# Three causal attentions: maxima pieces and peak rows taken earlier in each turn, future exponentials blanked by a select on GpSimd

**Profiler page.** How to read it: one execution, slowest core, us unless ns; L and a number is a source line. 1 busy time by engine, 2 the same in 40 slices (tenths; PEclk the granted TensorE clock), 3 DMA queues, 4 the chain that set the end, 5 groups by cost and what they waited for, 6 DMA issues and landing times. The chain is left out here.

```text
span 7094.9 us, 213811 instructions
## 1 busy us (share of the span) xinstructions
PE 6087.0 (86%) x80192; PEld 3598.2 (51%) x80192; DVE 5451.4 (77%) x9914; ACT 4048.9 (57%) x8862; POOL 2458.7 (35%) x1545
## 2 busy tenths in 40 slices
PE   6888688988888888888898889679999678888898
PEld 3333355655555665555565566434444333334555
DVE  6565699999999999999999999875555565554444
ACT  3444477777777777777777777563443334443221
POOL 1000266666666666666666666400000100000000
PEclk8888799999999999999999999889999878888999
DMA  2000122222222222222222222142222110000000
GB/s 70 27 27 27 35 62 56 59 71 59 57 68 62 58 58 72 58 59 69 60 60 63 67 58 61 33 160 72 54 71 55 44 49 26 28 27 28 1 0 12
DMA packets 326501, 370.09 MB, mean 52 GB/s; under 512 B 80208, under 2 KB 219600, under 8 KB 325584
## 3 DMA queue, kind: packets, MB, share of 16 engines
q1 hardware_dynamic: 325584, 357.87, 19.7%
HBM read 115.64 MB, written 39.85 MB: 22 GB/s over the span
## 5 line engine op out<-in xcount | busy, mean ns | idle before, releaser
L1588 POOL TENSOR_TENSOR rot_local<-raw_local,tab_local 128x512 f32<-128x512 f32 x768 | 1288.0, 1701 | 110.7 <-ACT raw_local L1790 96.7
L1629 PE MATMUL pA_local<-wqkv_local,xsT_local 128*128 128x512 f32 x2304 | 1196.0, 615 | 60.8 <-issue 34.4
L1596 POOL TENSOR_TENSOR qk_local<-qk_local,inv_local 128x1024 f32<-128x1024 f32 x384 | 733.9, 1911 | 1089.9 <-DVE inv_local L1952 892.4
L1913 DVE TENSOR_TENSOR qk_local<-raw_local,tab_local 128x512 f32<-128x512 f32 x768 | 1036.6, 1369 | 4.1 <-ACT raw_local L1790 4.1
L1830 ACT ACTIVATE pr_local<-pS_local,mx_local 128x64 f32<-128x64 f32 x3072 | 650.4, 368 | 69.2 <-DVE mx_local L1964 69.1
L1790 ACT ACTIVATE raw_local<-pA_local 128x512 f32<-128x512 f32 x768 | 461.1, 646 | 367.2 <-PE pA_local L1629 352.1
L1958 DVE TENSOR_TENSOR qk_local<-qk_local,rot_local 128x1024 f32<-128x1024 f32 x384 | 657.0, 1711 | 5.9
L832 DVE TENSOR_REDUCE peaks_low_rank<-ring_low_rank 128x1 f32<-128x512 f32 (+3 forms) x608 | 399.8, 663 | 324.4 <-PE ring_low_rank L717 209.1
L920 ACT ACTIVATE prob_low_rank<-s_low_rank 128x1024 f32<-128x1024 f32 (+3 forms) x384 | 311.0, 811 | 485.4 <-PE s_low_rank L770 267.1
L832 DVE TENSOR_REDUCE peaks_rope<-ring_rope 128x1 f32<-128x512 f32 (+3 forms) x608 | 376.5, 659 | 259.5 <-PE ring_rope L717 213.0
L832 DVE TENSOR_REDUCE peaks_mha<-ring_mha 128x1 f32<-128x512 f32 (+3 forms) x608 | 376.6, 659 | 259.2 <-PE ring_mha L717 212.5
(11 more groups left out here) (404 smaller groups left out, 12532.1 us busy)
## 6 DMA issues: line engine op xcount, KB each, us to landing
v_local<-vt_local SPq DMA_DIRECT2D x3072, 64.0 KB
scratch_low<-split_low_rank SPq DMA_DIRECT2D x64, 384.0 KB, 2.6
k_low_rank<-scratch_low SPq DMA_DIRECT2D x128, 128.0 KB
q_low_rank<-scratch_low SPq DMA_DIRECT2D x32, 384.0 KB
k_mha<-scratch_mha SPq DMA_DIRECT2D x96, 96.0 KB
wqkv_local<-in_local_wqkv SPq DMA_DIRECT2D x36, 256.0 KB, 3.4
k_rope<-scratch_mha SPq DMA_DIRECT2D x96, 96.0 KB
q_low_rank<-scratch_low SPq DMA_DIRECT2D x32, 256.0 KB
```

What stands on the lines that cost most here:

```text
L1588: ins_ = pool.tensor_tensor(ro[:, :, m * half:(m + 1) * half], rw[:, :, (1 - m) * half:(2 - m) * half], sine, ALU.mult)
L1596: pool.tensor_tensor(part, part, inv[:, m, :].unsqueeze(2).broadcast_to([P, H, DH]), ALU.mult).then_inc(scaled[m].sem, 1)
L1629: pe.matmul(bank_of(now, "p", j)[:], xsT[a.s % 4][:, 0:P], wqkv[:, j * CW:(j + 1) * CW], start=True, stop=True) \
L1913: dve.tensor_tensor(qk[a.s % 2][:, j, :].rearrange("p (h d) -> p h d", d=DH), raw[:, j, :].rearrange("p (h d) -> p h d", d=DH), table, ALU ...
```

**Starting point.**

- time, median of 3 runs: 7089.53 us (7087.12 to 7101.81)
- profiled execution: time / span: 7096.55 / 7094.9 us
- mean granted TensorE clock: 0.937
- TensorE busy: 6087.0 us, 86%
- VectorE busy: 5451.4 us, 77%
- ScalarE busy: 4048.9 us, 57%
- GpSimd busy: 2458.7 us, 35%
- DMA engines, queue q1: 19.7%
- mha attention, first to last score step: 107.4 to 785.3 us
- low_rank attention: 4802.7 to 5577.4 us
- rope attention: 5760.1 to 6437.8 us

**Task.**

```python
q = jnp.einsum('bsd,hdk->bhsk', embeddings, Wq) + bq[None, :, None, :]
k = jnp.einsum('bsd,hdk->bhsk', embeddings, Wk) + bk[None, :, None, :]
v = jnp.einsum('bsd,hdk->bhsk', embeddings, Wv) + bv[None, :, None, :]
scores = jnp.einsum('bhqk,bhsk->bhqs', q, k) / jnp.sqrt(jnp.float32(dk))
causal_mask = jnp.triu(jnp.ones((s, s), dtype=bool), k=1)
scores = jnp.where(causal_mask, jnp.float32(-1000000000.0), scores)
weights = jax.nn.softmax(scores, axis=-1)
ctx = jnp.einsum('bhqs,bhsk->bhqk', weights, v)
...
# low_rank: logits = A1 * A2 * SCALE, then the same causal softmax
# rope: q and k turned by cos and sin, then the same causal softmax
x = x + _layernorm(_L0_attn_ref(_layernorm(x, axis=-1), ...), axis=-1)
x = x + _layernorm(_L0_ffn_ref(_layernorm(x, axis=-1), ...), axis=-1)
x = x + _layernorm(_L1_attn_ref(_layernorm(x, axis=-1), ...), axis=-1)
x = x + _layernorm(_L1_ffn_ref(_layernorm(x, axis=-1), ...), axis=-1)
```

**Modification.** All far pieces of a turn are now done in the turn before, and their order is laid out anew: near pieces of the next turn at steps 2 to 7, far pieces at steps 9 to 24. The far peak rows of a turn are transposed at its very start instead of at step 5; the near ones at step 9 of the turn before instead of step 14. The near loads of q and k may start at step 16 of two turns ahead, where before near and far both waited for all steps of the turn before. The mask products of the scores are gone: GpSimd sets the future entries of each diagonal block of the exponentials to zero with one `affine_select` (128 x 2 x 128), preceded by a one-element product, and mix waits for it. The mask products of a piece with several heads become one product. The copies of the values are made within the turns.

```diff
--- before.py
+++ after.py
@@ -542,19 +542,20 @@
     near += [([(h, qt)], 0, (qt + 1) * P) for qt in (2, 3) for h in range(HG)]
     far = [([(h, CH + qt)], 0, CW) for qt in range(CH) for h in range(HG)]
     far += [([(h, CH + qt) for h, qt in segs], CW + k0, CW + k1) for segs, k0, k1 in near]
-    TAIL = 4
     FAR, NEAR = len(far), len(near)
     steps = [(qc, kt, hp) for qc in range(HALVES) for kt in range(CH * (qc + 1)) for hp in range(HG // 2)]
     NS = len(steps)
     LAST0 = 2 * CH - 1
-    OUT1, TURN1, OUT0, TURN0 = 4, 5, 12, 14
-    tail_at = {2: (FAR - TAIL, FAR - TAIL + 2), 3: (FAR - TAIL + 2, FAR)}
-    near_at = {s: (2 * (s - 7), min(2 * (s - 7) + 2, NEAR)) for s in range(7, 13)}
-    far_at = {13: (0, 1), 14: (1, 2)}
-    far_at.update({s: (2 * (s - 14), min(2 * (s - 14) + 2, FAR - TAIL)) for s in range(15, NS + 2)})
-    assert near_at[12][1] == NEAR and far_at[NS + 1][1] == FAR - TAIL
-    LEAD, PER = NEAR + 1 + FAR - TAIL, NEAR + FAR + 4
-    FAR_PEAKS, NEAR_PEAKS = LEAD + TAIL, LEAD + TAIL + 1 + NEAR + 3
+    OUT1, NEG0, TURN0, OUT0, FAR0, NEG1 = 4, 8, 9, 12, 9, NS
+    near_at = {s: range(2 * (s - 2), min(2 * (s - 2) + 2, NEAR)) for s in range(2, 8)}
+    far_at, j = {}, 0
+    for s in range(FAR0, NS + 1):
+        m = 2 if FAR - j > NS + 1 - s else 1
+        far_at[s] = range(j, j + m)
+        j += m
+    assert j == FAR
+    LEAD, PER = NEAR + 1 + FAR, NEAR + FAR + 4
+    NEAR_PEAKS = LEAD + NEAR + 1 + len(far_at[FAR0])
     RING = 3
     assert PER % RING == 0
     with ExitStack() as st_:
@@ -572,6 +573,7 @@
         npk = [sb(f"npk{n}", [P, 2, HH], BF16) for n in range(2)]
         npkT = [sb(f"npkT{n}", [2 * HH, P], BF16) for n in range(2)]
         prob = [sb(f"prob{n}", [P, 2, CW]) for n in range(4)]
+        turn_mark = sb("turn_mark", [1, 4 * CH])
         outT = [sb(f"outT{n}", [P, CW]) for n in range(2)]
         rec = [sb(f"rec{n}", [P, CH, HG]) for n in range(HALVES)]
         ring = [ps(f"ring{n}", [P, CW]) for n in range(RING)]
@@ -591,6 +593,8 @@
         negated = [c.new_signal(f"negated{half}", 1) for half in range(2)]
         s_ready = c.new_signal("s_ready", NS)
         exped = c.new_signal("exped", NS)
+        CUTS = [s for s, (qc, kt, hp) in enumerate(steps) if kt >= qc * CH]
+        cut = c.new_signal("future_cut", len(CUTS))
         pv = c.new_signal("pv_done", NS)
         o_copied = c.new_signal("o_copied", HALVES)
         rchain = c.new_signal("rec_chain", HALVES)
@@ -628,10 +632,9 @@
 
             def load(n, w):
 
-                if not (isinstance(n, int) and n <= 1):
-
-                    sp.wait_ge(s_ready.sem, s_ready.at(n - 1, 0))
                 for half, here in ((0, near_in[w]), (1, far_in[w])):
+                    if not (isinstance(n, int) and n <= 1):
+                        sp.wait_ge(s_ready.sem, s_ready.at(n - 1, 0) if half else s_ready.at(n - 2, 4 * CH))
                     cols = slice(half * CW, (half + 1) * CW)
                     for op, dst in ((0, q[w]), (1, k[w])):
                         for r in range(passes):
@@ -643,7 +646,7 @@
 
             def peak_rows(n, w, idx, half):
                 if half:
-                    sp.wait_ge(taken.sem, taken.at(n, FAR_PEAKS + 1))
+                    sp.wait_ge(taken.sem, taken.at(n, LEAD + 1 if isinstance(n, int) and n == 0 else LEAD))
                 elif isinstance(n, int) and n == 0:
                     sp.wait_ge(taken.sem, taken.at(0, NEAR + 1))
                 else:
@@ -682,18 +685,39 @@
                 pool.memset(v[w][:], 0.0).then_inc(ones_set.sem, 1)
             pool.wait_ge(ones_set.sem, ones_base + 4)
 
-            def pad_values(b, g, fresh):
-                n = b * NG + g
+            def pad_values(n, w, fresh):
                 if not fresh:
                     pool.wait_ge(pv.sem, pv.at(n - 1, 0))
-                pool.tensor_copy(v[g % 2][:].rearrange("p t (h c) -> p t h c", c=VC)[:, :, :, 0:9],
-                                 c.vk[:, bass.ds(b * TB, TB), g * HG:(g + 1) * HG, :]).then_inc(v_in.sem, 1)
-
-            for g in range(NG):
-                pad_values(0, g, g < 2)
-            with pool.Fori(1, B) as b:
-                for g in range(NG):
-                    pad_values(b, g, False)
+                pool.tensor_copy(v[w][:].rearrange("p t (h c) -> p t h c", c=VC)[:, :, :, 0:9],
+                                 c.vk[:, bass.ds(n // NG * TB, TB), bass.ds(n % NG * HG, HG), :]).then_inc(v_in.sem, 1)
+
+            def cut_future(n, s):
+                qc, kt, hp = steps[s]
+                if s not in CUTS:
+                    return
+                off = kt * P - qc * CW
+                part = prob[s % 4][:, :, off:off + P]
+                pool.wait_ge(exped.sem, exped.at(n, s + 1))
+                pool.tensor_tensor(turn_mark[:, CUTS.index(s):CUTS.index(s) + 1], c.one[0:1, 0:1], c.one[0:1, 0:1], ALU.mult)
+                pool.affine_select(out=part, in_=part, compare_op=ALU.is_ge, fill=0.0, base=0, pattern=[[0, 2], [1, P]],
+                                   channel_multiplier=-1).then_inc(cut.sem, 1)
+
+            def ahead():
+                pad_values(0, 0, True)
+                pad_values(1, 1, True)
+                cut_future(0, 0)
+                cut_future(0, 1)
+
+            def body(n, w, idx, first, more):
+                for s in range(2, NS):
+                    cut_future(n, s)
+                    if s == LAST0 + 1 and more and not first:
+                        pad_values(n + 1, 1 - w, False)
+                if more:
+                    cut_future(n + 1, 0)
+                    cut_future(n + 1, 1)
+
+            turns(pool, ahead, body)
 
         @block.tensor
         def _(pe):
@@ -707,14 +731,18 @@
             def piece(n, place, w, segs, k0, k1):
                 dst = free_place(n, place)
                 wide = k1 - k0
+                diag = k1 == (segs[0][1] + 1) * P
+                many = len(segs)
                 for m, (h, qt) in enumerate(segs):
-                    diag = k1 == (qt + 1) * P
                     out = dst[:, m * wide:(m + 1) * wide]
                     for r in range(passes):
                         ins_ = pe.matmul(out, q[w][0:rows, r, qt // CH, h, qt % CH * P:(qt % CH + 1) * P],
-                                         k[w][0:rows, r, k0 // CW, h, k0 % CW:k0 % CW + wide], start=r == 0, stop=r == passes - 1 and not diag)
-                    if diag:
-                        ins_ = pe.matmul(out[:, wide - P:wide], c.identb[:], c.mask_k[:], start=False, stop=True)
+                                         k[w][0:rows, r, k0 // CW, h, k0 % CW:k0 % CW + wide], start=r == 0,
+                                         stop=r == passes - 1 and not diag, skip_group_check=many > 1)
+                if diag:
+                    ins_ = pe.matmul(dst[:, 0:many * wide].rearrange("p (a b) -> p a b", b=wide)[:, :, wide - P:wide], c.identb[:],
+                                     c.mask_k[:].unsqueeze(1).broadcast_to([P, many, P]), start=False, stop=True,
+                                     skip_group_check=many > 1)
                 ins_.then_inc(filled.sem, 1)
...
@@ -745,7 +773,7 @@
                 for j in range(NEAR):
                     near_piece(0, place, 0, 0, j)
                 turn_peaks(0, place, 0, 0)
-                for j in range(FAR - TAIL):
+                for j in range(FAR):
                     far_piece(0, place, 0, 0, j)
                 for s in range(2):
                     score(0, 0, 0, s)
@@ -756,7 +784,6 @@
                 if s == 0 or s == LAST0 + 1:
                     pe.wait_ge(peak_in[w][qc].sem, peak_in[w][qc].at(idx, 32))
                 off = max(kt * P - qc * CW, 0)
-                diag = kt >= qc * CH
                 for j in range(2):
                     if j == 0:
                         pe.wait_ge(exped.sem, exped.at(n, max(s - 1, 0)))
@@ -765,9 +792,7 @@
                         kr = rows + 2 if r == passes - 1 else rows
                         ins_ = pe.matmul(s2[s % 2][:, j, off:CW], k[w][0:kr, r, kt // CH, h, kt % CH * P:(kt % CH + 1) * P],
                                          q[w][0:kr, r, qc, h, off:CW], start=r == 0,
-                                         stop=r == passes - 1 and not diag)
-                    if diag:
-                        ins_ = pe.matmul(s2[s % 2][:, j, off:off + P], c.identb[:], c.mask_q[:], start=False, stop=True)
+                                         stop=r == passes - 1)
                     if j == 1:
                         ins_.then_inc(s_ready.sem, 1)
                     if between:
@@ -775,8 +800,11 @@
 
             def mix(n, w, s):
 
-                pe.wait_ge(exped.sem, exped.at(n, s + 2))
                 qc, kt, _ = steps[s]
+                if s in CUTS:
+                    pe.wait_ge(cut.sem, cut.at(n, CUTS.index(s) + 2))
+                else:
+                    pe.wait_ge(exped.sem, exped.at(n, s + 2))
                 off = max(kt * P - qc * CW, 0)
```

(51 more changed lines are left out.)

**Estimate beforehand.** VectorE was to become the floor at 24.5 us a turn, turns near 31.5, with low_rank bound by TensorE. 7090 less 349 (mha and rope) and 83 (low_rank) gives 6658 us; predicted 6655, range 6560 to 6790.

**Outcome.** Run time went down by 6.2%.

The changed kernel takes 6656.91 us (median of 4 runs, 6654.21 to 6658.01) against 7091.58 us: ratio 0.9385, 95% interval 0.9368 to 0.9401. That is 435 us less.

What follows compares the result with a forecast made beforehand.

Steps and rivals of the forecast that it cites:

- The hole closes, 5.9 us a turn: In mha and rope, TensorE's 5.88 us wait for the far peak rows ahead of step 8 disappears every turn.
- The clock comes back: Behind step 8 in mha and rope, 10.8 us at clock 0.50 shrink to some 6.3, saving 4.5 us a turn.
- Masks 3.2 us a turn: In each attention, 32 score mask products a turn cost 99 ns per weight load, 3.2 us a turn.
- The select gives back 2.4 us a turn: Mix waits 0.2 to 0.4 us for GpSimd's select at each of 8 mixes, losing 2.4 us a turn.
- VectorE becomes the floor, at 31.5 us a turn: VectorE's 24.5 us a turn becomes the floor; with pieces and score chain a turn is near 31.5, gaining 10.9.
- low_rank 83 us: TensorE-bound low_rank gains 5.2 us a turn: masks 3.7, hole and clock 2.5, less 1 for selects; 83 us.
- Nothing outside the attentions: The change acts only in the three attentions, 16 turns each; the sum has no term for the rest.
- The way to end slower: Each of 8 mixes waits 1.5 us more for the select, clock stays low: 7285 us; chance of slower 0.04.

**Why the prediction was right, and which of its terms were wrong.**

The main cause of the outcome is one place in the DMA queue. In the kernel before, the far peak rows stood behind 16 loads of the next turn; TensorE stood still ahead of step 8 (5.88 us in the turn shown, 82.5 us in the 16 turns of mha) and ran at half clock behind it, in mha and rope alike. Sending only the near loads ahead took the kernel from 7100 to 6768 us, 332 of the 435 us.

- **The hole closes, 5.9 us a turn: right.** The prediction took the wait of one turn for all 16. It holds for the 14 between the first and the last (5.5 to 6.1 us), but the first waits 0.7 us and the last 1.6, and the mean is 5.2. The time that TensorE waited for these rows in mha fell from 82.5 us in 16 turns to 0.6 us in the changed kernel. With only the near loads moved, the wait at step 8 of the turn shown was 0.82 us.
- **The clock comes back: right in kind, and near in size.** The prediction took 4.5 us a turn for the stretch at 1.2 GHz. With 24 products that count for nothing put into the hole, and the rows landing as late as before, the clock stayed up and mha and rope turns became 4.8 us shorter in the mean. That mean holds the first and the last turn, which only pay for the added products; a turn between them gained 5.9 us, as the low clock reached past step 11. Steps 8 to 11 took 5.36 us in place of 10.04. The Trainium skill, "TensorE: Matmul & The Clock Gate", section "HAM oscillation — how this bites in real kernels", describes this pattern, a wait for a DMA in every tile behind which TensorE starts slowly, and advises reordering the work so that TensorE doesn't stop for it; the runs agree, with 9.1 us a turn for the moved loads. The same page's "Terms" price throttled time at the half that the clock withholds: as an estimate 5.0 us for the 10.04 us, against 4.7 measured.
- **Masks 3.2 us a turn: about twice too large.** The prediction charged each of the 32 score mask products of a turn its 99 ns weight load. They cost 1.5 us a turn in mha and 1.75 in low_rank, measured by leaving them out: in the trace consecutive products start 0.06 us apart, so the loads overlap with the products before them.
- **The select gives back 2.4 us a turn: wrong, it gives back nothing.** It takes 396 ns, near the 455 ns of the copy that it was sized by, with 183 ns for the product ahead of it. But mix at step s reads exponentials of steps s-3 and s-2, and TensorE does the score products of step s, and pieces, in between; the select ends in their shadow. Without mask and select the attentions were 1.8 us shorter in all. That this error and the one before it largely cancel (net 0.8 us a turn predicted, 1.4 measured in mha) is luck.
- **VectorE becomes the floor, at 31.5 us a turn: the time near, the engine wrong.** The 31.5 us come from no sum: the prediction's own terms take 42.4 us a turn to 30.7, and VectorE's work is 24.5 of them. The turn takes 30.2 us, VectorE is busy 78% of the attention (377.10 of 483 us) and TensorE 98% (472.45). The gain was 12.2 us a turn, not 10.9.
- **low_rank 83 us: 69.5 measured.** Hole and clock gave 1.9 us a turn with the near loads moved (2.5 predicted), the score masks 1.75 (3.7 with the joined ones predicted), and the selects took nothing (1 predicted). The rest of the new order gave 0.7, for which the prediction had only the joined masks.
- **Nothing outside the attentions: wrong by 22 us.** The local blocks took 16.2 us more and the rest 6.2. So 391.5 us of gain in mha and rope where 349 were forecast, 69.5 where 83 were, and a loss of 22 that was not forecast meet at 438.6 us between the profiled spans, beside a forecast of 432. The total is closer than its terms.

Of the 12.2 us a turn in mha, 9.1 come from the near loads alone and 1.4 from the select in place of the products. The remaining 1.6 us belong to the pieces spread over the steps, the earlier far rows and the joined piece masks together. Part of it is the rest of the hole: with only the near loads moved TensorE still waited 15.1 us in 16 turns for the rows, and with the new order and the masks as products it did not wait for them at all. The changes behind the 1.6 us were not tried one by one.

The way to end slower that the prediction named, mix waiting 1.5 us for each select with the clock low, did not occur: mix waited 9.9 us in 16 turns of mha, and the clock in that attention is 0.99.

**What to carry to other kernels.**

When a small transfer that an engine waits for is issued on an in-order queue, count what stands ahead of it: here 16 loads, which held the queue for 14.0 us. Price a hole on TensorE at its length plus the half-clock stretch that follows it, where the trace shows one, read at both clocks from the trace, and test the second part by filling the hole with products that count for nothing. An operation added on another engine can cost next to nothing if the reader already lags by a step: 1.8 us in three attentions for a select of 396 ns on each diagonal block. A gain ahead of a fixed wait is mostly given back there until the wait is gone: in mha 0.1 us of 0.6 stayed ahead of step 8.

**What the hardware showed beyond that.**

The 16 loads of a turn held SyncE's queue from 494.54 to 508.54 us in this mha turn of the kernel before, and the far peak rows, copied out by VectorE at 503.57, were issued at 508.68:

```profile
494.54 4.13 SPq L641 DMA_DIRECT2D q_mha<-scratch_mha  x5
498.85 2.59 SPq L641 DMA_DIRECT2D k_mha<-scratch_mha  x3
501.66 4.11 SPq L641 DMA_DIRECT2D q_mha<-scratch_mha  x5
505.95 2.59 SPq L641 DMA_DIRECT2D k_mha<-scratch_mha  x3
```

The queue's own instruction for a load of k was busy 0.797 us in the median; peak rows of 4 KB landed 1.7 us after their issue:

```profile
L641 SPq DMA_DIRECT2D k_mha<-scratch_mha x96: 779/797/819, 81.7 to 727.9; - x96
...
q_mha<-npkT_mha SPq DMA_DIRECT2D x62, 4.0 KB, 1.7
```

That is why so little data (a DMA share of 0.09 in mha) made so late a transfer. The Trainium skill, "DMA: Bandwidth & Descriptors", section "Anatomy of one DMA — SWDGE (gpsimd) path", gives about 2.0 us fixed for a DMA issued by GpSimd. These were issued by SyncE, for which the trace has 1.7 us.

A short hole did not always cost the clock. In this low_rank turn of the kernel before TensorE waited 1.52 us for its rows; the window that holds the wait and the one behind it show a granted clock of 1.00:

```profile
5214.49 0.60 PE L766 MATMUL s_low_rank<-q_low_rank,k_low_rank 96*128 96x512 bf16 x2 [1.52 <-DMA q_low_rank<-npkT_low_rank]
...
5206.00:5216.00 10.00, 8.48 (x88) 5.14 (x87) 4.37 (x11) 2.78 (x5) 0.00 (x0) 1.00 0.79 179
5216.00:5226.00 10.00, 10.00 (x66) 4.70 (x65) 6.21 (x13) 5.61 (x6) 0.00 (x0) 1.00 0.00 0
```

In the kernel with the filled hole, whose low_rank code is the same, TensorE stopped twice in step 2 of a turn, while the loads of the next turn ran at a DMA share of 0.91 to 0.96, and the clock went to 0.50. One turn later it waited 2.46 us for its rows ahead of step 8 (the last line), and that turn shows a clock of 1.00:

```profile
5011.11 0.82 PE L771 MATMUL s_low_rank<-q_low_rank,k_low_rank 96*128 96x384 bf16 x2 [3.28 <-issue]
5014.24 1.01 PE L714 MATMUL ring_low_rank<-k_low_rank,q_low_rank 96*128 96x512 bf16 x2 [2.21 <-issue]
...
5005.00:5010.00 5.00, 2.82 (x25) 1.27 (x22) 1.67 (x3) 2.45 (x3) 0.45 (x1) 0.98 0.96 245
5010.00:5015.00 5.00, 1.68 (x5) 0.68 (x6) 0.00 (x0) 0.00 (x0) 0.00 (x0) 0.50 0.91 244
...
5076.33 0.61 PE L771 MATMUL s_low_rank<-q_low_rank,k_low_rank 96*128 96x512 bf16 x2 [2.46 <-DMA q_low_rank<-npkT_low_rank]
```

Both waits in step 2 are put down to "issue", that is, to nothing that the profile shows. In low_rank the idle time so labelled ahead of the weight loads of scores and pieces was 60.6 us before and 103.2 us here; ahead of the products themselves it was nothing before and 36.1 us here (the two overlap in time). The program runs turns 1 to 14 two by two in a loop whose code for a turn begins with its step 2. All six slow turns (counted from 0 they are 3, 5 and so on to 13) are the first of their two and stop in step 2, for 5.1 to 7.1 us each, so these stops come right behind the loop's jump back. Whether they come from the supply of instructions beside the loads was not tried.

And stretches with the same code differ between programs: the six local blocks took from 4015.8 to 4053.1 us in the seven kernels, 0.9%, with the means of the same VectorE and GpSimd instructions shifting by a few per cent. By form, VectorE's product and GpSimd's product on the same data, of the kernel before and then of the changed kernel:

```profile
L1913 DVE TENSOR_TENSOR qk_local<-raw_local,tab_local 128x512 f32<-128x512 f32 x768 | 1036.6, 1369 | 4.1 <-ACT raw_local L1790 4.1
L1588 POOL TENSOR_TENSOR rot_local<-raw_local,tab_local 128x512 f32<-128x512 f32 x768 | 1288.0, 1701 | 110.7 <-ACT raw_local L1790 96.7 <-DVE tab_local L1892 12.2 <-issue 1.3
```

```profile
L1936 DVE TENSOR_TENSOR qk_local<-raw_local,tab_local 128x512 f32<-128x512 f32 x768 | 1059.9, 1399 | 3.2 <-ACT raw_local L1813 3.2
L1611 POOL TENSOR_TENSOR rot_local<-raw_local,tab_local 128x512 f32<-128x512 f32 x768 | 1254.2, 1658 | 133.2 <-ACT raw_local L1813 119.4 <-DVE tab_local L1915 12.2
```

One became slower (1369 to 1399 ns) where the other became faster (1701 to 1658 ns). That the two engines disturb each other and drift in phase would fit, but no run tested it, so it stays open; it does say that a difference of under 0.5% between two programs here can't be put down to an edit without looking at the stretch that was edited.
